# Scores in four 64x64 tiles, bias rows folded in the prologue, a ScalarE loop of four turns, new order lists

**Profile.** One profiled execution on the slowest core, in us unless ns is written; L12 is line 12 of the kernel. 1 busy time (PEld: TensorE's weight loads), 2 busy tenths in 40 slices (PEclk: granted clock), 3 DMA queues, 4 the chain that ended last, 5 costly groups with the idle time before them and its releaser, 6 DMA issues.

```text
span 3371.0 us, 71476 instructions
## 1 busy us (share of the span) xinstructions
PE 2990.0 (89%) x19520; PEld 2204.6 (65%) x19520; DVE 2802.8 (83%) x5825; ACT 2715.9 (81%) x10244; POOL 775.8 (23%) x1111
## 2 busy tenths in 40 slices
PE   2689999999999999999999999999999998999986
PEld 1466676666676666676666666666666666666664
DVE  3688988888988888988888988888988888988883
ACT  1688888888888888888888888888888887888883
POOL 1212222222222222222222221222221222221221
PEclk9799999999999999999999999999999999999998
DMA  5000101000101000101100001000101101001100
GB/s 160 20 25 25 32 25 33 27 26 25 30 25 33 27 26 25 30 25 33 28 26 25 29 24 33 29 26 25 28 24 33 29 28 29 24 24 33 29 17 10
DMA packets 166407, 101.66 MB, mean 30 GB/s; under 512 B 36697, under 2 KB 165709, under 8 KB 166221
## 3 DMA queue, kind: packets, MB, share of 16 engines
q1 hardware_dynamic: 166220, 99.97, 10.4%
HBM read 56.26 MB, written 10.01 MB: 20 GB/s over the span
## 4 chain that ended last, share of the span: by engine, by line
PE 55%; DVE 19%; issue 12%; SPq 4%; ACT 3%; DMA 2%; POOL 1%; DVEq 0%; ACTq 0%; POOLq 0%
PE gen_ps L623 17%; PE gen_ps L755 13%; PE gen_ps L709 6%; PE gen_ps L673 4%; SPq L556 4%; PE gen_ps L690 3%; DVE E L920 3%; PE scores_ps L664 2%; ACT X L802 2%; PE scores_ps L652 2%; DVE X L929 2%; PE gen_ps L718 2%; PE gen_ps L631 2%; PE gen_ps L684 2%; DVE res L964 2%
## 5 line engine op out<-in xcount | busy, mean ns | idle before, releaser
L802 ACT ACTIVATE X<-X,nm 128x128 f32<-128x128 f32 x1536 | 596.0, 405 | 56.7 <-DVE nm L945 55.8
L802 ACT ACTIVATE E<-scores_ps,nm 128x128 f32<-128x128 f32 x1536 | 542.3, 406 | 24.2 <-DVE nm L912 24.0
L912 DVE TENSOR_REDUCE nm<-scores_ps 128x8 f32<-128x1024 f32 x320 | 390.3, 1220 | 182.0 <-PE scores_ps L652 113.6
L623 PE MATMUL gen_ps<-f_buf,up_w 128*128 128x256 f32 x2048 | 466.1, 383 | 0.8 <-ACT f_buf L459 0.8
L1052 POOL TENSOR_SCALAR_AFFINE_SELECT X<-X 128x1024 f32<-128x1024 f32 x192 | 211.2, 1100 | 1100.8 <-DVE X L939 1100.0
L755 PE MATMUL gen_ps<-down_w,hidden 128*128 128x256 f32 x2048 | 459.7, 379 | 0.0
L802 ACT ACTIVATE X<-scores_ps,nm 128x128 f32<-128x128 f32 x1024 | 362.3, 400 | 116.6 <-issue 60.9
L673 PE MATMUL gen_ps<-ident,X 128*128 128x128 f32 x2560 | 380.0, 283 | 79.2 <-ACT xv_t L476 39.8
L929 DVE SCALAR_TENSOR_TENSOR X<-E,rz,decay 128x128 f32<-128x128 f32 x1536 | 431.0, 350 | 3.7 <-DVE E L920 0.5
L920 DVE TENSOR_TENSOR_SCAN E<-chain,E 128x1024 f32<-128x1024 bf16 x192 | 429.8, 2238 | 0.0
L623 PEld LDWEIGHTS gen_ps<-f_buf,up_w 128*128 128x128 f32 x2048 | 382.7, 191 | 70.5 <-issue 21.9
(11 more groups left out here) (124 smaller groups left out, 5491.7 us busy)
## 6 DMA issues: line engine op xcount, KB each, us to landing
k_diag<-k_f SPq DMA_DIRECT2D x768, 32.0 KB, 1.9
xk_diag<-xk_f SPq DMA_DIRECT2D x1024, 8.0 KB, 1.8
ctx_f<-in_ctxT SPq DMA_DIRECT2D x32, 256.0 KB, 3.2
ctx_t<-in_ctx SPq DMA_DIRECT2D x32, 256.0 KB, 2.8
x_f<-in_xT SPq DMA_DIRECT2D x32, 256.0 KB, 2.6
x_t<-in_x SPq DMA_DIRECT2D x32, 256.0 KB, 2.6
cx_f<-in_ctxT SPq DMA_DIRECT2D x32, 256.0 KB, 2.7
out<-out_t SPq DMA_DIRECT2D x32, 256.0 KB, 2.2
```

What stands on the lines that cost most here:

```text
L623: mm = nc.tensor.matmul(ps[:, i * T:(i + 1) * T], w[:, k, c * P:(c + 1) * P], src[:, k, :], start=(k == 0), stop=(k == C - 1))
L802: a = nc.scalar.activation(dst[:, cols], src[:, cols], ACT.Exp, bias=minus_max[:, h:h + 1], accum_out=sums[:, h:h + 1])
L912: nc.vector.tensor_reduce(nm1[:, UNIT[u], :], unit_heads(scores_ps[SLOT[u]][:, :]), AX_X, ALU.max, negate=True).then_inc(max1_done, 1)
```

**Starting point.**

| what | value |
|---|---|
| median of three runs | 3373.2 us (3372.44 to 3375.31) |
| the profiled execution's own time | 3372.7 us |
| its span from first to last instruction | 3371.0 us |
| mean granted TensorE clock | 0.970 |
| PE busy | 2990.0 us (89%), 19520 instructions |
| DVE busy | 2802.8 us (83%) |
| ACT busy | 2715.9 us (81%) |
| POOL busy | 775.8 us (23%) |
| chain that ended last | PE 55%, DVE 19%, issue 12%, SPq 4% |
| longest waits of PE | 115.0 us for x_tok (L991 to L718), 56.9 us at the start, 39.8 us for xv_t (L476 to L673), 34.3 us for res (L964 to L684) |

**Computes.**

```python
def attention(q, k, v, src_mask, dam, zero_pad, gammas):   # q is k here: one projection kW
    scores = einsum('bhqd,bhkd->bhqk', q, k) / sqrt(dk)
    sc = softmax(where(dam, scores, NEG)) * src_mask * dam
    dist = sqrt(clip((sum(sc) - cumsum(sc)) * abs(i - j), 0))
    te = clip(exp(dist * -softplus(gammas)), 1e-5, 1e5)
    p = softmax(where(dam, where(src_mask, scores * te, NEG), NEG))
    return einsum('bhqk,bhkd->bhqd', p, v)                  # row 0 is zeroed in layer 2
def transformer_layer(...):
    k = key @ kW.T + kb;  q = query @ kW.T + kb;  v = values @ vW.T + vb
    x = layernorm(query + concat(attention(...)) @ oW.T + ob)
    if apply_pos:                                           # layers 0 and 2
        x = layernorm(x + relu(x @ w1.T + b1) @ w2.T + b2)
y = layer0(ctx);  x = layer1(x);  x = layer2(x, x, y)
# cross attention over ctx: q = x @ wq, k = ctx @ wk, v = ctx @ wv, 16 heads
scores = scores / sqrt(16) * m - (1 - m) * 1e10             # m: pad mask over the keys
out = layernorm(softmax(scores) @ v @ wo + bo + x)
```

**Change tried.**

1. Mask, padding term and scores of a unit are written by products on 64x64 quarters of the array (key or feature rows by queries), where before the mask took the whole array and the scores two 64x128 halves. The mask tile is laid out anew, with more and smaller DMAs in the prologue, and the waits of this step stand as instructions of their own.
2. Nine rows of bias were added by products in every group; three stay. Two value biases are folded through the output projection, and the others into the norm's offset, the bias columns of `up`, `k` of layer 2 and `q`, by 44 small products on TensorE and some work of VectorE in the prologue.
3. ScalarE's loop has four turns to a body.
4. The lists of TensorE, ScalarE, VectorE, GpSimd and SyncE and the assignment of the general banks are new; the steps are the same, but some copies out of PSUM move between ScalarE and VectorE.

```diff
-ROWS = 9
+ROWS = 3
+O_ROWS, V2_ROW = (0, 1), 2
 ...
-def run_turns(eng, turn_of):
-    for it in BEFORE:
+def run_turns(eng, turn_of, body=1):
+    first = GROUPS - (GROUPS - LATEST - 1) // body * body
+    for it in range(first):
         turn_of(Now(it))
-    with eng.Fori(*LOOP) as it:
-        turn_of(Now(it))
+    with eng.Fori(first, GROUPS, body) as it:
+        for i in range(body):
+            turn_of(Now(it + i if i else it))
 ...
-            run_turns(act, turn_of)
+            run_turns(act, turn_of, 4)
 ...
 # reading q out of PSUM (ScalarE or VectorE); k as before
-                last = (nc.vector.tensor_scalar(dst, ps[:, :], XSCALE, None, ALU.mult) if vector
-                        else nc.scalar.mul(dst, ps[:, :], XSCALE))
+                for c in range(C):
+                    # dst = q_f chunk c, bias = q_bias column c, scale = XSCALE
+                    last = tensor_scalar(dst, src, scale, bias, mult, add)   # or activation(Identity)
 ...
 # SyncE, prologue: the mask tile
-                sp.dma_start(dam_bias[l][:, :, :], src).then_inc(toeplitz_in, 16)
+                for bank in range(2):
+                    for c in range(C):
+                        h = l * H + c * 4 + bank * 2
+                        for half in range(2):
+                            src = bass.AP(dam_rows_dram.tensor, h * P * 2 * S + S + half * HALF * (2 * S - 1),
+                                          [[2 * S - 1, HALF], [P * 2 * S, 2], [1, S]])
+                            dst = dam_bias[l][bank * HALF:(bank + 1) * HALF, half, c * 2 * S:(c + 1) * 2 * S]
+                            sp.dma_start(dst.rearrange("p (j s) -> p j s", s=S), src).then_inc(toeplitz_in, 16)
 ...
+            sp.wait_ge(rows_ready, 1)
+            sp.wait_ge(pool_ready, 1)
+            for i in range(3):
+                sp.dma_start(row_bias[i:i + 1, :, :], rows_parts[:, i, :]).then_inc(rows_out, 16)
 ...
 # TensorE, prologue
+            pe.wait_ge(v_cols_ready, 1)
+            rows_ps, cols_ps = gen_ps[0], gen_ps[1]
+            for l in range(2):
+                for k in range(C):
+                    mm = nc.tensor.matmul(rows_ps[0:ROWS, 0:D], v_cols[:, l, k, :], o_w[l][:, k, :],
+                                          start=(l == 0 and k == 0), stop=(l == 1 and k == C - 1))
+            mm.then_inc(folds_ready, 1)
+            def fold(col, w, which):
+                for k in range(C):
+                    mm = nc.tensor.matmul(cols_ps[:, col:col + 1], w[:, k, :], bias_cols[:, which, k:k + 1],
+                                          start=(k == 0), stop=(k == C - 1))
+                return mm
+            # fold() for 16 chunks of up_w, 2 of k_w[2], 2 of xq_w
+            pe.wait_ge(rows_out, 16 * 3)
 ...
 # TensorE, scores of unit u
-                pe.wait_ge(scores_free[p], bank_order[p].before(now, d, ("scores", u)))
+                halves = [slice(i * HALF, (i + 1) * HALF) for i in range(2)]
+                quarters = ((0, 0), (0, 1), (1, 0), (1, 1))
+                wait_apart(pe, scores_free[p], bank_order[p].before(now, d, ("scores", u)))
+                if not is_layer(u):
+                    wait_apart(pe, loaded["pad_bias"], 32 * (g + 1))
+                for bank, half in quarters:
+                    rows = halves[bank]
+                    dst = out[halves[half], bank * BANK:(bank + 1) * BANK]
+                    if is_layer(u):
+                        nc.tensor.matmul(dst, ident_bf[rows, rows], dam_bias[u[0]][rows, half, :], start=True, stop=False)
+                    else:
+                        bias = pad_bias[rows, b * S:(b + 1) * S].unsqueeze(1).to_broadcast([HALF, BANK // S, S])
+                        nc.tensor.matmul(dst, pad_ones[rows, :], bias, start=True, stop=False)
                 if is_layer(u):
-                    for bank in range(2):
-                        nc.tensor.matmul(out[:, bank * BANK:(bank + 1) * BANK], ident_bf[:, :], masks[:, bank, :, :],
-                                         start=True, stop=False)
-                    pe.wait_ge(diag_in[p], ...)
-                    for c in range(C):
-                        for bank in range(2):
-                            rows = slice(bank * HALF, (bank + 1) * HALF)
-                            mm = nc.tensor.matmul(out[:, bank * BANK + c * 2 * S:bank * BANK + (c + 1) * 2 * S],
-                                                  k_f[l % 2][rows, c, b * S:(b + 1) * S],
-                                                  k_diag[rows, p, c * 2 * S:(c + 1) * 2 * S], start=False, stop=(c == C - 1))
+                    wait_apart(pe, diag_in[p], ...)
+                    q, n = k_f[u[0] % 2], C
                 else:
-                    ...   # the same with ones3, pad_bias, q_f and xk_diag, 512 columns each
+                    wait_apart(pe, xdiag_in[p], ...)
+                    read_out(pe, now, d, ("q",), apart=True)
+                    q, n = q_f, 1
+                wide = BANK // n
+                for i in range(n):
+                    for bank, half in quarters:
+                        rows = halves[bank]
+                        queries = slice(b * S + half * HALF, b * S + (half + 1) * HALF)
+                        keys = (k_diag if is_layer(u) else xk_diag)[rows, p, i * wide:(i + 1) * wide]
+                        mm = nc.tensor.matmul(out[halves[half], bank * BANK + i * wide:bank * BANK + (i + 1) * wide],
+                                              q[rows, i if is_layer(u) else u[2], queries], keys,
+                                              start=False, stop=(i == n - 1))
 ...
 # output projection, down, values: the row is added for o of layers 0 and 1 and v of layer 2 alone
-                    mm = add_row(out, row)
+                    if l < 2:
+                        mm = add_row(out, O_ROWS[l])
 ...
-                    mm = add_row(out, 6 + FFN_LAYERS.index(l))
 ...
-                    return token_major(ps, v_w[l], (ctx_f, x_f, f_buf)[l], l)
+                    return token_major(ps, v_w[l], (ctx_f, x_f, f_buf)[l], V2_ROW if l == 2 else None)
 ...
 # VectorE, prologue
+            link(nc.vector.tensor_tensor(norm_b[:, 0:3, :], norm_b[:, 0:3, :], norm_more[:, 0:3, :], ALU.add))
+            link(nc.vector.tensor_tensor(norm_b[:, 4, :], norm_b[:, 4, :], norm_more[:, 3, :], ALU.add))
+            dve.wait_ge(folds_ready, 1)
+            link(nc.vector.tensor_tensor(rows[:, :], rows[:, :], gen_ps[0][0:ROWS, 0:D], ALU.add))
+            split(rows, rows_parts, rows_ready)
+            dve.wait_ge(folds_ready, 2)
+            # three more small operations make up_bias, k_bias of layer 2 and q_bias
```

More of the change, by code:

```diff
@@ L34 @@
 FIRST_KEY_MASK = [1, 1, 0]
+BIAS_COLS = 6
+ROWS = 3
+O_ROWS, V2_ROW = (0, 1), 2
 FFN_LAYERS = [0, 2]
@@ L41 @@
 SEED = 1
-TENSOR = [(1, ("up", 0, 2)), (1, ("up", 0, 3)), (0, ("k", 0)), (1, ("down", 0)), (2, ("att", (3, 0, 0))),
[6 rows of a table removed]
[L50 to L53, removed]
[4 rows of a table removed]
@@ L93 @@
[L93 to L105, removed]
+TENSOR = [(1, ("scores", (2, 1))), (1, ("up", 0, 3)), (0, ("k", 0)), (1, ("up", 0, 0)), (2, ("att", (3, 0, 0))),
+    (2, ("pt", (3, 1, 1), 0)), (2, ("pt", (3, 1, 1), 1)), (1, ("down", 0)), (1, ("kx",)), (2, ("pt", (3, 1, 0), 0)),
+    (0, ("scores", (0, 0))), (2, ("pt", (3, 1, 0), 1)), (2, ("att", (3, 1, 1))), (1, ("pt", (2, 0), 0)),
+    (0, ("scores", (0, 1))), (2, ("att", (3, 1, 0))), (1, ("turn", 0, 2)), (1, ("pt", (2, 0), 1)), (1, ("v", 2)),
[4 rows of a table added]
+    (0, ("att", (0, 0))), (0, ("att", (0, 1))), (1, ("turn", 2, 2)), (1, ("q",)), (0, ("o", 0)),
+    (0, ("pt", (1, 0), 0)), (0, ("pt", (1, 0), 1)), (1, ("scores", (3, 0, 1))), (0, ("pt", (1, 1), 0)),
+    (0, ("pt", (1, 1), 1)), (0, ("att", (1, 0))), (0, ("att", (1, 1))), (1, ("scores", (3, 0, 0))), (0, ("o", 1)),
+    (1, ("vx",)), (1, ("scores", (3, 1, 0))), (1, ("pt", (3, 0, 1), 0)), (0, ("turn", 1, 1)),
+    (1, ("pt", (3, 0, 0), 0)), (1, ("pt", (3, 0, 1), 1)), (0, ("k", 2)), (1, ("pt", (3, 0, 0), 1)),
+    (1, ("scores", (3, 1, 1))), (0, ("turn", 0, 1)), (1, ("att", (3, 0, 1))), (0, ("up", 0, 1)),
+    (0, ("scores", (2, 0))), (0, ("up", 0, 2))]
@@ new lines @@
+SCALAR = [(2, ("exp1", (3, 1, 0))), (2, ("pt", (3, 0, 0), 1)), (2, ("exp1", (3, 1, 1))), (2, ("spread", (3, 0, 1))),
+    (1, ("exp1", (2, 0))), (1, ("exp1", (2, 1))), (1, ("up", 0, 3)), (0, ("k", 0)), (1, ("up", 0, 0)),
+    (1, ("ln", (2, 0))), (1, ("root", (2, 0))), (1, ("effect", (2, 0))), (1, ("ln", (2, 1))),
+    (2, ("spread", (3, 0, 0))), (1, ("root", (2, 1))), (2, ("pt", (3, 1, 1), 0)), (1, ("effect", (2, 1))),
[3 rows of a table added]
+    (0, ("ln", (0, 0))), (1, ("spread", (2, 1))), (0, ("root", (0, 0))), (0, ("effect", (0, 0))), (0, ("k", 1)),
[4 rows of a table added]
+    (0, ("root", (1, 1))), (0, ("spread", (0, 0))), (0, ("effect", (1, 1))), (0, ("spread", (0, 1))),
[4 rows of a table added]
@@ new lines @@
```

(151 more changed lines are left out.)

19 lines of the change are left out of this document (1 added, 18 removed), and 54 rows, old and new, of tables (SCALAR, TENSOR, VECTOR).

**After the run.** New time over old: 0.969, so faster.

| | before | after |
|---|---|---|
| median of four runs | 3374.3 us (3372.4 to 3376.6) | 3271.3 us (3260.8 to 3275.7) |
| ratio of after to before | | 0.969, 95% interval 0.9666 to 0.9714 |
| span of the profiled execution | 3371.0 us | 3270.9 us |
| mean granted TensorE clock | 0.970 | 0.960 |
| first product of the first group | 56.9 us | 86.4 us |

A forecast was written before the change was run, and what follows sets the result against it. The prediction took TensorE to bound the loop. Savings of 4.6 us a group, about 147 us, less 37 us lost in the loop and 12 us of prologue, left about 98 us: 3275 us, between 3215 and 3330.

The forecast's parts named there:

- 147 less 37 us: Loop: 4.6 us a group saved, about 147 us in all, less a quarter, 37 us, estimated lost.
- TensorE sets the pace: Loop: TensorE bounds it, busy 917 of the middle 1000 us, against VectorE 862 and ScalarE 839.
- Four quarters overlap, 2.6 us a group: Mask and scores: mask falls from 0.53 to about 0.27 us, scores stay near 1.06; 0.26 us for ten units.
- The rival by which the tiles pass only two at a time: Scores: quarters overlap two at a time, about 1.06 us more in 320 units, near 3650 us; any slower result 0.08.
- Twelve row products, 1.3 us: Bias rows in each group: six rows in two sequences make twelve fewer products, 0.11 us each, 1.3 us saved.
- ScalarE's gap at the loop's edge, 0.7 us a turn: ScalarE's loop: a 2.47 us gap delays a copy TensorE waits for; three of four gaps go, saving 0.7 us.
- 37 us lost to VectorE's order and the separate waits on TensorE: Loop: VectorE, busy 90% of a 96 us group, begins to bind and new waits cost something; 37 us lost.
- 12 us of prologue: Prologue: grows by 12 us, as small products, a split of rows and a store follow the last weight load.

**Why the prediction was right, and which terms missed.**

The kernel took 3271.3 us where 3275 us, within 3215 to 3330, was forecast. That the total came so near is partly luck, since errors of opposite sign cancelled: the loop gave 126 us where 147 less 37 us was forecast, and the prologue cost 29.5 us where 12 us was. Three of its terms stand and three do not.

- **TensorE sets the pace: it stood for the changed kernel.** Putting twelve row products back into the changed kernel, on a row of zeros and with nothing else altered, made it 3313.8 us, 42.5 us slower, as twelve times 0.11 us in 32 groups say. The chain of waits alone would not have said so: it gives TensorE 41% after the change, and 55% before. Under the lists of before it holds only in part: there shorter products return about half of their time, as the table below shows.
- **Four quarters overlap, 2.6 us a group: it stood.** The mask fell from 0.53 to 0.24 us, and the scores from 1.06 to 0.96 us; 0.09 us of this went to the change of tile shape, which now falls ahead of the mask. That is about 0.3 us a unit and 3.0 us a group. With mask and scores written as before, the changed kernel took 3325.6 us: 65 us came back in the loop, two thirds of the 95 us that 320 units hold, because TensorE's idle time shrank from 8.1 to 6.9 us a turn, and 13 us was saved in the prologue. The rival by which the tiles pass only two at a time, near 3650 us, is out. (Its figure does not add up either: 1.06 us in 320 units on top of 3275 us is 3614 us, and about 3697 us if the mask gains nothing.) The Trainium skill's page "TensorEngine Tiling (Array Packing)", under "Key Properties", says that changing the tiling mode drains TensorE while tiles of one mode run independently; the trace agrees, with about 0.1 us where a unit begins and none between mask and scores.
- **Twelve row products, 1.3 us: it stood,** with 1.37 us a turn measured.
- **ScalarE's gap at the loop's edge, 0.7 us a turn: missed.** With one turn to a body again the kernel took 3266.7 us, no slower. The gap returned (55.6 us of idle time in 28 places against 11.9 us in 6), but in the new order TensorE does not wait for xv_t, the copy behind it, with either body. Under the lists of before it did, 39.8 us with one turn to a body and 9.4 us with four. Seeing an idle gap in one turn's chain, I priced it as though the order would stay.
- **37 us lost to VectorE's order and the separate waits on TensorE: the order was judged wrongly.** I treated the new lists as a risk that costs a little. In sum nothing like 37 us was lost: the shorter products hold about 4.3 us a turn, 134 us in 31 turns, and the loop gave 126 us. But that is the new lists' doing. With the lists of before, everything else changed, the kernel took 3329.8 us, so 59 of the 103 us are gone without them: a turn of 98.32 us instead of 96.49, VectorE leading the chain, and the 115 us wait for x_tok as before. That binding of VectorE's order, which I foresaw for the changed kernel, is what happens under the old lists. What the separate waits cost was not tried.
- **12 us of prologue: less than half of what it cost.** The first product moved from 56.9 to 86.4 us, 29.5 us. The terms can be read from two timelines, first before and then after:

```profile
41.61 1.89 SPq L533 DMA_DIRECT2D dam_bias<-dam_rows  x3
...
56.94 3.75 PE L623 MATMUL gen_ps<-ctx_f,k_w 128*128 128x256 f32 x8 [56.94 <-DMA ctx_f<-in_ctxT]
```

```profile
38.25 15.62 SPq L548 DMA_DIRECT2D dam_bias<-dam_rows  x24
...
64.64 3.57 PE L630 MATMUL gen_ps<-o_w,v_cols 128*3 128x256 f32 x8 [64.64 <-DMA norm_b<-in_ln_beta]
68.14 13.81 PE L636 MATMUL gen_ps<-bias_cols,up_w 128*128 128x1 f32 x64
...
83.52 1.84 PE L636 MATMUL gen_ps<-bias_cols,xq_w 128*128 128x1 f32 x8
86.38 3.75 PE L666 MATMUL gen_ps<-ctx_f,k_w 128*128 128x256 f32 x8 [1.01 <-issue]
```

The mask tile's 24 DMAs take 15.62 us to issue instead of 1.89 us for 3, and the loads that TensorE waits for are issued behind them on the same queue, so its first product of all starts at 64.6 us, where it started at 56.9 us before. With the mask tile back in 3 DMAs (and the old scores) the first product of the first group came at 73.2 us, 13.2 us sooner. From 64.6 us on, the 44 small products fill 21 us. Forty of them have a single column, yet each takes 0.43 us, two records of 0.21 us, and the weight load engine is busy 17.1 of the 18 us from 68 to 86 us. These products run in a stretch where TensorE is slow: the first group's eight records take 3.75 us right behind them and 1.89 us in the loop, although the profile gives the clock as 1.00 there. With the lists of before, a part of the same small products fell in a stretch at full clock, where a record took about 0.1 us, and the first group began at 82.2 us. Without 38 of the 40 (those biases left out) the first product of the first group began 10.6 us sooner and the kernel took 3248.1 us, 23 us less.

**The main cause of the 103 us.** A turn of the loop fell from 100.57 to 96.49 us because TensorE's products became shorter by about 4.3 us a turn (3.0 us in mask and scores, 1.3 us in bias rows), and because the new order lets that reach the end. The two belong together, as four kernels show:

| turn, us | products of before | shorter products |
|---|---|---|
| lists of before | 100.57 (3375 us) | 98.32 (3330 us) |
| new lists | 101.62 (3409 us) | 96.49 (3271 us) |

Under the old order the shorter products give 2.25 us a turn, about half of what they hold. Under the new order they give 5.13 us, more than they hold. The new order by itself is a loss of 34 us. (The right column has the folds, the separate waits and the long ScalarE body as well. The body was worth nothing under the new lists. Under the old it was not tried alone, but the wait for xv_t that it shortens fell by 30 us there, so of the 2.25 us up to 1 us may be the body's.)

The surplus of about 0.8 us a turn goes with TensorE's clock, which the records show either full or at half (1.2 of 2.4 GHz). In the kernel before it falls to half about once a turn, behind waits such as 3.42 us for x_tok, and in the changed kernel once as well, behind waits such as 1.99, 0.95 and 0.67 us close together. With the new lists and the old products it falls twice in every turn: at that place, and again behind a wait of 1.67 us for att_f, which the changed kernel passes at full clock. The time at half clock is twice the span times what the mean clock lacks to one: 262 us in the changed kernel, 375 us with the new lists and the old products, 202 us in the kernel before. Those 113 us between the first two are 3.5 us a turn, in which at most half, 1.8 us, can be lost; 0.8 us is to be explained. Under the lists of before the shorter products brought no such return: 202 us with the old products and 259 us with the shorter ones. This agrees in size, but no run moved the clock by itself, so the clock's part is argued and not shown. The Trainium skill's page "TensorE: Matmul & The Clock Gate", under "HAM oscillation — how this bites in real kernels", describes a kernel whose wait for a DMA in every round of its loop puts the engine back to its slower clock each time; the trace agrees that this can recur with each turn, with a granted clock of 0.50, here behind waits for other engines.

**What to carry to other kernels.**

A fixed order of work and the lengths of its steps are one design. Shorter steps under the old order may give half of what they hold, and the new order under the old steps may be a loss (here 2.25 of 4.3 us a turn, and 34 us slower), so judge an order only with the steps it was made for, and price both in a two by two table. The share of an engine in the chain is no price: put a known amount of work back and see how much returns. Work moved to a prologue is paid once but in full, and single-column products or strings of small DMAs ahead of the first group cost by their number, not by their bytes: 24 DMAs took 15.62 us to issue where 3 for the same tile took 1.89 us.

**What the runs showed of the hardware.**

- Four 64x64 tiles take float32 products at once: sixteen records in 0.96 us, where eight on two 64x128 tiles took 1.06 us, and a mask in four 512-column bfloat16 products on such tiles held TensorE 0.24 us, where two on the whole array held it 0.53 us.
- A change of tile shape costs about 0.1 us where it happens: a stretch of eight full-array records took 1.92 us before a 64x64 product and 1.83 us before a full-array one.
- Products of a single column, each on a full float32 weight tile of its own, took 0.21 us a record (43 records from 71 to 80 us at a clock of 0.50, with the lists of before) and about 0.1 us (20 records from 68 to 70 us at 1.00). Two records are a product.
- The clock's record can read 1.00 where TensorE works at half its pace: in the changed kernel the first group's eight records take 3.75 us at 86.4 us, ahead of the first entry of the clock's record, where eight such records take 1.89 us in the loop. With the lists of before the same eight take 3.75 us at 82.2 us, and there the record has begun and reads 0.50.
- TensorE's clock can fall to 0.50 once in every turn of a loop that keeps it busy 92% of the time, and how often depends on the order of work alone: about once a turn and a mean clock of 0.970 with the old lists, twice a turn and 0.945 with the new ones, for the same products.
